# VectorE's order in a slot: the hidden block's low half ahead of the normed tile and of the adapter's z

## The edit

In VectorE's loop over the slots, `hidden(g - 1)` is called before the normed tiles and the adapter's low halves of slot g - 1, where it was called after them. Nothing else differs.

```diff
             for g in sorted(SLOT):
+                if 0 <= g - 1 < NQ:
+                    hidden(g - 1)
                 for e in SLOT.get(g - 1, ()):
                     normed(e)
                 for e in SLOT.get(g - 1, ()):
                     bottleneck(e)
-                if 0 <= g - 1 < NQ:
-                    hidden(g - 1)
                 for e in SLOT[g]:
                     turn(e)
```

## The program it belongs to

```python
x = x + _L0_cond_ref(...)            # 5-point stencil and x(1-x), coefficients per sample
# adapter, twice, Wd (512x128) and Wu (128x512) picked per sample:
z = relu(x @ Wd + bd)
y = x + z @ Wu + bu
x = x + layernorm(y) * g + b
# MLP and recurrence over the 16 samples l:
h = gelu(x[l] @ W1 + b1)             # 512 -> 2048
h = layernorm(h) * g1 + be1
phi = layernorm(h @ W2 + b2) * g2 + be2   # 2048 -> 512
s = (1 - a) * s + a * phi
if (l + 1) % 4 == 0:                 # ckpt is the s of two samples back
    s = layernorm(gelu(concat(s, ckpt) @ Wt + bt)) * gt + bet
x[l] = x[l] + s
```

## The kernel as it stood

| | before |
|---|---|
| time, median of three | 1843.94 us (1839.62 to 1847.74) |
| time of the profiled execution | 1844.96 us |
| its span in the trace | 1842.4 us |
| mean granted clock of TensorE | 0.981 |
| busy: TensorE, VectorE, ScalarE, GpSimd | 1706.4, 1343.8, 792.3, 823.9 us |
| TensorE busy, 440 to 880 us | 432.64 of 440 us |
| TensorE busy, 92 to 138 us | 19.73 of 46 us |
| chain that ended last, by engine | PE 41%, DVE 21%, POOL 12%, issue 11%, DMA 7% |

### Its profile

One profiled execution on the slowest core, in us unless ns is written; L12 is line 12 of the kernel. 1 busy time (PEld: TensorE's weight loads), 2 busy tenths in 40 slices (PEclk: granted clock), 3 DMA queues, 4 the chain that ended last, 5 costly groups with the idle time before them and its releaser, 6 DMA issues.

```text
span 1842.4 us, 25553 instructions
## 1 busy us (share of the span) xinstructions
PE 1706.4 (93%) x7805; PEld 761.4 (41%) x7805; DVE 1343.8 (73%) x2036; ACT 792.3 (43%) x1780; POOL 823.9 (45%) x1068
## 2 busy tenths in 40 slices
PE   1648879999999999999999999999999999999997
PEld 0213334444444444444444444444444444444443
DVE  4787668878776877878776787878778687877433
ACT  2344434443444444444444444444444344444331
POOL 2274345545444545545444454545444354543112
PEclk9779989999999999999999999999999999999999
DMA  8326655665645565565646356475646446555422
GB/s 286 86 62 133 143 117 107 125 127 107 136 101 132 101 125 125 105 140 116 147 94 148 82 104 139 107 156 113 144 98 123 96 104 148 113 112 101 80 56 52
DMA packets 563988, 216.22 MB, mean 117 GB/s; under 512 B 516328, under 2 KB 532744, under 8 KB 561162
## 3 DMA queue, kind: packets, MB, share of 16 engines
q1 hardware_dynamic: 560732, 207.23, 53.9%
q10 hardware_dynamic: 3120, 7.37, 1.1%
HBM read 71.91 MB, written 16.78 MB: 48 GB/s over the span
## 4 chain that ended last, share of the span: by engine, by line
PE 41%; DVE 21%; POOL 12%; issue 11%; DMA 7%; SPq 4%; ACT 3%; DVEq 0%; POOLq 0%; ACTq 0%
PE phi L1035 16%; PE hp L1021 15%; DMA late<-late 5%; DVE late L771 4%; POOL tiny L511 4%; PE fp L1092 4%; DVE tiny L806 3%; POOL lh L511 3%; DVE y L771 3%; DVE xr L771 2%; POOL x L511 2%; DVE hl L771 2%; PE fp L1002 2%; POOL la L511 2%; PE fp L1074 2%
## 5 line engine op out<-in xcount | busy, mean ns | idle before, releaser
L1021 PE MATMUL hp<-w1s,x3t 128*128 128x512 f16 x3072 | 713.5, 382 | 34.1 <-DVE late L771 32.6
L1035 PE MATMUL phi<-w2s,late 128*128 128x512 f16 x3072 | 705.7, 380 | 0.0
L511 POOL TENSOR_TENSOR tiny<-tiny 128x1 f32<-128x1 f32 x544 | 263.9, 485 | 739.3 <-DVE tiny L775 511.4
L1021 PEld LDWEIGHTS hp<-w1s,x3t 128*128 128x128 f16 x3072 | 300.2, 98 | 409.0 <-DVE late L771 40.4
L1035 PEld LDWEIGHTS phi<-w2s,late 128*128 128x128 f16 x3072 | 301.0, 98 | 363.9 <-issue 2.9
L639 ACT ACTIVATE hp<-hp 128x512 f32<-128x512 f32 x256 | 148.8, 581 | 365.5 <-PE hp L1023 364.2
L631 ACT ACTIVATE hl<-xr 128x512 f16<-128x512 f32 x128 | 80.5, 629 | 378.8 <-DVE xr L771 365.3
L771 DVE SCALAR_TENSOR_TENSOR late<-hp,late 128x512 f16<-128x512 f32 x256 | 174.5, 682 | 69.8 <-ACT late L645 69.5
L771 DVE SCALAR_TENSOR_TENSOR xr<-y,tiny,xr 128x512 f32<-128x512 f32 x128 | 172.8, 1350 | 69.2 <-POOL tiny L511 69.2
L631 ACT ACTIVATE late<-hp 128x512 f16<-128x512 f32 x256 | 153.0, 598 | 85.3 <-DMA late<-late 78.1
L645 ACT ACTIVATE late<-hp 128x512 f16<-128x512 f32 x256 | 151.4, 591 | 0.0
(11 more groups left out here) (122 smaller groups left out, 1658.0 us busy)
## 6 DMA issues: line engine op xcount, KB each, us to landing
xin<-in_x SPq DMA_DIRECT2D x16, 1024.0 KB
out<-xr SPq DMA_DIRECT2D x48, 256.0 KB, 3.0
wraw<-in_L_cond_W SPq DMA_DIRECT2D x32, 256.0 KB, 3.1
xin<-in_x SPq DMA_DIRECT2D x32, 252.0 KB
wraw<-in_L_cond_down_w SPq DMA_DIRECT2D x16, 256.0 KB, 2.9
wraw<-in_L_cond_up_w SPq DMA_DIRECT2D x16, 256.0 KB, 3.6
vec<-in_L_cond_ln_g SPq DMA_DIRECT2D x16, 256.0 KB, 3.8
vec<-in_L_cond_ln_b SPq DMA_DIRECT2D x16, 256.0 KB, 4.5
```

The costliest lines, as they stand in the source:

```text
L511: pool.tensor_tensor(out_, a, b, op).then_inc(done, 1)
L1021: pe.matmul(h, x3t[:, u, k, j * P:(j + 1) * P], w1s[:, v, k, cols], start=(k == 0 and u == 0 and v == 0), stop=False)
L1035: last = pe.matmul(phi[:, n % 2], ht[:, q % 4, u, k], w2s[:, v, NT * fc + k], start=(fc == 0 and k == 0 and t == 0), stop=(fc == FB - 1 an ...
```

## Forecast, written ahead of the run

TensorE was taken to bound the kernel. Gains of 10 us (steady part) and 5 us (early), less 4 us for later adapter halves and some 3 us of reappearing waits, net 8 us: 1836 us from 1844, between 1826 and 1847.

## Timing with the edit

The kernel needs nearly the same time, 0.39% less.

| | before | after |
|---|---|---|
| time, median of ten | 1843.81 us (1839.62 to 1848.94) | 1836.11 us (1835.3 to 1839.55) |
| ratio, 95% interval | | 0.9961 (0.9952 to 0.9970) |
| span of the profiled execution | 1842.4 us | 1835.3 us |
| mean granted clock of TensorE | 0.981 | 0.979 |
| TensorE busy, 440 to 880 us | 432.64 us | 435.32 us |

The account below looks back on a forecast made before the run.

Parts of the forecast that it names:

- What bounds the kernel, and which waits can shrink: 250 to 1770 us: TensorE bounds, hardly stops; its waits for the hidden block's low half, 13.8 us, can shrink, 10 taken.
- How they shrink: VectorE's slot: the low half starts at 193.00 instead of 194.18 us, 1.18 us earlier, filling the 0.51 us root wait.
- the normed tile and its copy 0.17 us later: Same VectorE slot: the normed tile moves from 193.51 to about 193.68 us, 0.17 us later, and ScalarE's copy with it.
- the 17 waits as 0.8 us each: TensorE, 250 to 1770 us: 17 waits of 0.8 us lie below 1.18 us; neighbours share a cause, so 10 us won.
- The early part: Ahead of 250 us: about four of TensorE's early waits for the hidden block's low half give 1.2 us each, 5 us.
- The cost, adapter halves that come 0.68 us later: Where VectorE is behind, about 6 of 17 places: the adapter's low half comes 0.68 us later, 4 us lost.
- The net: Whole kernel: 10 and 5 us won, 4 us and some 3 us of reappearing waits lost, net 8 us: 1836 us.
- The way to a slower kernel: VectorE behind wherever TensorE waits: all 17 adapter waits grow 0.68 us (11.6 us), 1855 us; slower by over 0.5%: 0.09.

## Afterwards

### Why the time came out as predicted, and where the reasons did not

**The main cause.** The kernel went from 1843.81 to 1836.11 us because VectorE no longer stands idle for 0.51 us, waiting for GpSimd's reciprocal root, in the adapter slots in which nothing that comes next waits for the normed tile. Two such slots of a sample's eight let VectorE go on 0.6 us sooner each; in the other six nothing moved. TensorE, which was busy for 432.6 of the 440 us from 440 to 880 us, stops behind VectorE in 26 places between 250 and 1770 us, fewer than two per sample, and VectorE comes to many of them earlier, by 1.43 to 1.47 us at the stop at 460 us. Its stops of 250 to 1770 us fell from 23.6 to 16.9 us. With the hidden block's low half moved ahead of the normed tile alone the kernel took 1835.43 us; moved ahead of the adapter's low half alone, 1843.64 us (before: 1844.80 us on that chip); moved in three of eight adapter slots only, those with no copy of the normed tile next, 1836.33 us (before: 1844.08 us on that chip).

**What bounds the kernel, and which waits can shrink: held.** The prediction took TensorE's waits for the hidden block's low half, 13.8 us in the steady part, as all that the change can win there, and 10 us of them as won. They fell to 6.3 us, so by 7.5 us.

**How they shrink: this step failed.** The prediction priced all of them by one place, in which the low half stands right behind a normed tile, comes 1.18 us earlier itself and frees its PSUM bank. Only one of the 17 stops, 0.77 us long, stands like that. At 460 us the low half on which TensorE waits follows the stencil and the update of s, in the same order before and after, and TensorE's stop still fell from 1.83 to 0.65 us. And in the five of eight slots where ScalarE's copy of the normed tile comes next, the earlier low half is worth nothing that can be measured: what VectorE no longer waits for the root it then waits for the copy. Over the span 63.8 us of the first wait went and 54.7 us of the second came. The prediction had the normed tile and its copy 0.17 us later; counted from the operation ahead of them, the normed tile came 0.02 us later (1.30 against 1.28 us, near 439 us). What it missed is that the old order had hidden the copy behind the low half. It also took the 17 waits as 0.8 us each, below 1.18 us, which is their mean: four were longer, up to 1.83 us, and were only shortened. That the size came out near is luck: VectorE's accumulated lead of 1.45 us happens to be about as large as the 1.18 us that the prediction gave to each place by another way.

**The early part: mis-sized.** Predicted was a gain of 5 us ahead of 250 us. The waits for the hidden block did fall there, by 4.5 us (18.8 to 14.3), but those for the adapter rose by 4.1 us (40.8 to 44.9), nearly all of it at one stop (3.11 to 7.26 us near 147 us). With the old order kept up to slot 47, the new one from slot 48, the kernel took 1837.17 us, ratio 0.9963 to the kernel before, against 0.9961 for the whole change: the early part is worth about nothing, within some 3 us.

**The cost, adapter halves that come 0.68 us later: this term failed, though 4.1 us is near the predicted 4.** In the steady part nothing was lost (9.8 to 9.3 us), where VectorE has idle time ahead of the adapter's half, as the prediction had said of one place. The 4.1 us of the early part are mostly a wait that moved: at the stop near 147 us TensorE arrived 3.1 us sooner, and the adapter's half came 1.05 us later, of which 0.6 us is the hidden block's low half ahead of it. Nor does either pass alone make them: the adapter waits ahead of 250 us sum to 42.0 us with the low half moved ahead of the adapter's half alone and to 35.4 us with it moved ahead of the normed tile alone (40.8 before). The first of these changed the time by a factor 0.9995 (0.9982 to 1.0007).

**The net:** predicted were 15 us won and 7 us lost. In the profiled executions TensorE's waits for the two low halves ahead of 250 us change by about nothing in sum (59.6 to 59.2 us), and those of 250 to 1770 us, new ones included, fall by 6.7 us. The way to a slower kernel, all 17 adapter waits longer by 0.68 us, did not come: over the span they went from 50.6 to 54.2 us.

**What the old order would win if the root came earlier.** With the old order and the normed tile released after GpSimd's first operation (the reciprocal root computed and not used, so that the adapters' norms are wrong) the kernel took 1824.77 us, with the new order and the same release 1836.20 us. So the new order gains only because of a wait on GpSimd, and it keeps two costs that the early release in the old order doesn't have: the wait for ScalarE's copy, and a normed tile that takes 1.3 us on the average instead of 0.75 us. How the 20 us between 1844.80 us (before, same chip) and 1824.77 us divide between the idle time and that duration stays open.

### What to carry to other kernels

Filling an engine's idle time with other ready work helps only where nobody waits for the work that is pushed back; ask, for every slot, who reads it next, and compare the wait that goes with the wait that comes. Where the busiest engine is nearly saturated and stops a few times per period, look for the idle time of the engine it waits for several slots ahead of the stop too, and not only at the stop. The gain from an order of work is tied to the wait that it hides: remove the wait and the order can turn into a loss. And a price read at one stop holds for the others only if the same operations stand ahead of them; here one of 17 was like that.

### What the runs showed of the hardware

The same VectorE operation, the normed tile (128x512 fp32, two of its inputs in SBUF), takes 0.75 us or 1.68 us, by whether a GpSimd addition is under way when it starts. VectorE and GpSimd of the kernel before:

```profile
426.22 1.26 POOL L511 TENSOR_TENSOR xr<-xr,vec 128x512 f32<-128x512 f32 x1
426.34 1.69 DVE L771 SCALAR_TENSOR_TENSOR xr<-y,tiny,xr 128x512 f32<-128x512 f32 x1 [0.50 <-POOL tiny L511]
```

and of the kernel with the old order and the early release:

```profile
417.50 0.75 DVE L775 SCALAR_TENSOR_TENSOR xr<-y,tiny,xr 128x512 f32<-128x512 f32 x1
417.85 1.53 POOL L512 TENSOR_TENSOR xr<-xr,vec 128x512 f32<-128x512 f32 x1
```

Started 0.12 us behind GpSimd's addition, it took 1.69 us; started 0.35 us ahead of GpSimd's, it took 0.75 us and GpSimd 1.53 instead of 1.26 us. In the kernel before, 82 of the 128 normed tiles started 0.11 to 0.13 us behind such an addition, since GpSimd goes on to its next one as soon as the root is done, and took about 1.68 us; the other 46 took about 0.75 us. In the old order with the early release none of the 128 started behind one, and all took about 0.75 us. The averages are 1350 ns before, 1342 ns after the change and 752 ns with the early release. The Trainium skill, SBUF — State Buffer, "Who interferes with whom", says that a VectorE instruction with two SBUF inputs contends with a GpSimd instruction that reads SBUF and that the order of issue decides who is blocked; by that rule, these traces agree. The cost falls on whoever comes second, 0.94 us on VectorE or 0.27 us on GpSimd here.

In the profiled execution after, the last 24 matmuls took 7.03 us, where they took 5.34 us before:

```profile
1829.29 5.34 PE L1092 MATMUL fp<-wts,late 128*128 128x512 f16 x24
```

```profile
1820.49 7.03 PE L1092 MATMUL fp<-wts,late 128*128 128x512 f16 x24
```

After, the granted clock was 0.50, the lower level of 1.2 GHz, from 1822 to 1824 us, 0.58 in the microsecond behind and 1.00 from 1825 us on; before, it was 1.00, the upper level of 2.4 GHz, through all of these matmuls, 1829 to 1835 us. TensorE had stopped for the same 2.57 us ahead of them in both. The changed kernel was 8.8 us ahead when these matmuls began and 7.1 us at the end of the span: the 1.7 us between these two figures, of one profiled execution each, is of the clock.
